# Layer 2 of a graph network: halves scored in another order, with part of each mask on GpSimd

### Which function is being tuned?

```
def _L1_gnn_ref(X, A, W, b, a_s, a_r):      # A: 6144 x 6144, mostly zero
    H = X @ W.T + b
    s = H @ a_s
    r = H @ a_r
    e = leaky_relu(A * s + A * r.T, negative_slope=0.2)
    masked = where(A > 0, e, -9e15)
    att = softmax(masked, axis=1)
    return att @ H
```

### What does the change do?

Halves are now scored in the order first half of slot 0, first half of slot 1, second half of slot 0, second half of slot 1. On VectorE the product of the next half stands between the leaky step and the maximum of this one, the second half's maximum starts from the first's, and the reduction that joined the two is gone. GpSimd makes the first 1024 of the 3072 columns of each mask, ScalarE the other 2048, from the third late half on. TensorE opens the PSUM banks for the next half before it turns the block and no longer after it. ScalarE's order within a step changes as well: the mask comes first and the exponentials behind a copy.

```diff
...
+        HALVES = 2 * SLOTS1
+
+        def half_at(i, h):
+            h, i = h % HALVES, i + h // HALVES
+            return i, 2 * (h // 4) + h % 2, h % 4 // 2
...
-            for q in range(NQ):
+            def first_columns(n):
+                i, s, c = half_at(0, n)
+                pool.wait_ge(half_full[s][c], 16 * len(LOADS[c]) * (i + 1))
+                pool.wait_ge(half_max, n - 3)
+                pool.tensor_scalar(mask[n % 4][:, 0:LW], slot[s][:, c * HALF:c * HALF + LW], 0.0, None,
+                                   ALU.is_le).then_inc(first_masked, 1)
+
+            def add_residual(q):
                 pool.wait_ge(fin_scaled, q + 1)
                 pool.wait_ge(xm_loaded, 16 * (q + 1))
                 pool.tensor_tensor(fin, fin, x1_in, ALU.add).then_inc(fin_out, 1)
+
+            for n in range(EH + 2, 2 * NT + 8):
+                if n < 2 * NT:
+                    first_columns(n)
+                if n % 4 == 3 and n >= 11:
+                    add_residual(n // 4 - 2)
...
-                act.activation(mask[buf][:], slot[s][:, c * HALF:(c + 1) * HALF], ACT.Relu,
+                a = 0 if isinstance(n, int) and n < EH + 2 else LW
+                act.activation(mask[h % 4][:, a:], slot[s][:, c * HALF + a:(c + 1) * HALF], ACT.Relu,
                                scale=STEEP, bias=ones[:]).then_inc(mask_ready, 1)
...
+            def step(i, h, first=False, fresh=False, masked=False, ahead=True):
+                q = 2 * i + h // 4 - 1
+                v = 3 * (h % 4)
+                if ahead and not masked:
+                    masks(i, h + 1)
+                if not (first and v == 0):
+                    evacuate1(q, v - 1, first)
+                exps(i, h - 3, fresh)
+                if v == 0:
+                    if ahead:
+                        relus(i, h + 1)
+                    evacuate1(q, 0, first)
+                else:
+                    evacuate1(q, v, first)
+                    if ahead:
+                        relus(i, h + 1)
+                evacuate1(q, v + 1, first)
+                if v == 0 and not first:
+                    copy_sums(q - 1, h // 4 % 2)
+                if h % 4 == 1 and not first:
+                    scale_out(q - 1, h // 4 % 2)
...
-                    pe.wait_ge(exp_done, 2 * (c + 1) if first else 2 * (2 * q + 1) + c + 1)
+                    pe.wait_ge(exp_done, 4 * q + 2 * (c + 1))
...
                 for v in range(VU):
+                    n = 4 * q + 5 + v // 3
+                    more = not last or n < 2 * NT
+                    if v % 3 == 0 and more:
+                        open_leaky(n)
                     turn1(q, qs, v, first)
                     if v == 0 and not first:
                         gather1(q - 1, 1 - qs, VU - 1)
                     if v >= 1:
                         gather1(q, qs, v - 1)
-                    n = 4 * q + 5 + v // 3
-                    if not last or n < 2 * NT:
-                        if v % 3 == 0:
-                            open_leaky(n)
-                        if v % 3 == 1:
-                            add_r(n, (v // 3 + 1) % 2)
+                    if v % 3 == 1 and more:
+                        add_r(n, (v // 3 + 1) % 4 // 2)
...
+                if not (isinstance(n, int) and n < EH + 2):
+                    vec.wait_ge(first_masked, n - EH - 1)
...
-                vec.tensor_tensor_reduce(half, half, mask[buf][:], 1.0, LOWEST, ALU.subtract, ALU.max,
-                                         maxes[:, s, c:c + 1]).then_inc(half_max, 1)
+                if c:
+                    vec.wait_ge(half_max, n - 1)
+                met(vec)
+                vec.tensor_tensor_reduce(half, half, mask[h % 4][:], 1.0, maxes[:, s, 0:1] if c else LOWEST, ALU.subtract,
+                                         ALU.max, maxes[:, s, c:c + 1]).then_inc(half_max, 1)
...
-            def row_max(i, s):
-                vec.wait_ge(half_max, nth(i, s, 1) + 1)
-                vec.tensor_reduce(top[:], maxes[:, s, 0:4 if isinstance(i, int) and i == 0 and s < EARLY else 2], AX.X, ALU.max).then_inc(top_ready, 1)
-                vec.wait_ge(top_ready, SLOTS1 * i + s + 1)
-                vec.tensor_scalar(negmax[:, s:s + 1], top[:], -1.0 / UNIT, None, ALU.mult).then_inc(max_ready, 1)
+            def row_max(i, h):
+                n = HALVES * i + h
+                _, s, c = half_at(i, h)
+                vec.wait_ge(half_max, n + 1)
+                vec.tensor_scalar(negmax[:, s:s + 1], maxes[:, s, c:c + 1], -1.0 / UNIT, None, ALU.mult).then_inc(max_ready, 1)
...
-            def step(i, s, first):
-
-                q = 2 * i + s // 2 - 2
-                if s % 2 == 0 and not first:
-                    finish(q, s // 2)
-                score(i, s, 0)
-                score(i, s, 1)
-                row_max(i, s)
+            def step(i, h, first=False, ahead=True):
+                score_leaky(i, h)
+                if ahead:
+                    score_product(i, h + 1)
+                score_max(i, h)
+                if h % 4 == 0 and not first:
+                    finish(2 * i + h // 4 - 2, h // 4)
+                if h % 4 >= 2:
+                    row_max(i, h)
```

More of the change, by code:

```diff
@@ L288, in build @@
         mask_ready = sem("mask_ready")
+        first_masked = sem("first_masked")
         sums_copied = sem("sums_copied")
@@ L527, in seed_next, with masks @@
                     load_carry(g + 1)
-            def masks(i, s, c):
-                i, s = at_slot(i, s)
-                n = nth(i, s, c)
+            def masks(i, h):
+                n = HALVES * i + h
+                i, s, c = half_at(i, h)
                 act.wait_ge(half_full[s][c], 16 * len(LOADS[c]) * (i + 1))
@@ L535, in masks @@
                     act.wait_ge(half_max, n - 3)
-                buf = n % 4 if isinstance(n, int) else (2 * s + c) % 4
-                act.activation(mask[buf][:], slot[s][:, c * HALF:(c + 1) * HALF], ACT.Relu,
+                a = 0 if isinstance(n, int) and n < EH + 2 else LW
+                act.activation(mask[h % 4][:, a:], slot[s][:, c * HALF + a:(c + 1) * HALF], ACT.Relu,
                                scale=STEEP, bias=ones[:]).then_inc(mask_ready, 1)
@@ L542, in epilogue @@
                 if g == NG - 2:
-                    masks(0, 0, 1)
-                    masks(0, 1, 1)
+                    masks(0, 2)
+                    masks(0, 3)
                 ln_seed(epi_act, epi_vec, g, "out", estat)
@@ L569, in _, with relus @@
                 if NG - 4 <= g < NG - 2:
-                    masks(0, g - (NG - 4), 0)
+                    masks(0, g - (NG - 4))
             copy_acc(NG - 1)
-            def relus(i, s, c):
-                i, s = at_slot(i, s)
-                n = nth(i, s, c)
+            def relus(i, h):
+                n = HALVES * i + h
+                i, s, c = half_at(i, h)
                 act.wait_ge(leaky_opened, n - EH + 1)
@@ L581, in relus, with exps @@
                                bias=s08_col[:, bass.ds(SLOTS1 * i + s, 1)]).then_inc(relu_ready, 1)
-            def exps(i, s, c, first):
-                i, s = at_slot(i, s)
+            def exps(i, h, fresh=False):
+                q = 2 * i + h // 4
+                i, s, c = half_at(i, h)
                 act.wait_ge(max_ready, SLOTS1 * i + s + 1)
-                if c == 0 and not first:
-                    act.wait_ge(fin_vec.sem, fin_vec.at(2 * i + s // 2 - 2, "total"))
+                if h % 4 == 0 and not fresh:
+                    act.wait_ge(fin_vec.sem, fin_vec.at(q - 2, "total"))
                 half = slot[s][:, c * HALF:(c + 1) * HALF]
@@ L591, in exps, with evacuate1 @@
                                accum_out=sums[:, s, c:c + 1]).then_inc(exp_done, 1)
-            def evacuate1(i, s, v, first):
-                i, s = at_slot(i, s)
-                n = (2 * i + s // 2) * VU + v
+            def evacuate1(q, v, first=False):
+                n = q * VU + v
                 act.wait_ge(probs_turned, n + 1)
@@ L615, in scale_out @@
                 mm.then_inc(fin_scaled, 1)
[L617 to L629, removed]
-                    if ahead:
[L631 to L638, removed]
+            def step(i, h, first=False, fresh=False, masked=False, ahead=True):
[7 more added lines that the diff above has]
+                if v == 0:
+                    if ahead:
+                        relus(i, h + 1)
[9 more added lines that the diff above has]
+                    scale_out(q - 1, h // 4 % 2)
             last = NG - 1
             epi_exp(last)
-            masks(0, 2, 0)
+            masks(0, EH)
             ln_seed(epi_act, epi_vec, last, "out", estat)
-            relus(0, 2, 0)
-            masks(0, 2, 1)
+            relus(0, EH)
+            masks(0, EH + 1)
             seed_next(last)
@@ L649, in _ @@
             epi_r(last)
[L650 to L655, removed]
-            with act.Fori(1, NI - 1) as i:
[L657 to L662, removed]
+            exps(0, 0, True)
```

(60 more changed lines are left out.)

### What did one profiled run look like?

How to read it: one execution, slowest core, us unless ns; L and a number is a source line. 1 busy time by engine, 2 the same in 40 slices (tenths; PEclk the granted TensorE clock), 3 DMA queues, 4 the chain that set the end, 5 groups by cost and what they waited for, 6 DMA issues and landing times.

```text
span 1581.1 us, 19906 instructions
## 1 busy us (share of the span) xinstructions
PE 1467.9 (93%) x6685; PEld 1049.8 (66%) x6685; DVE 1230.7 (78%) x1875; ACT 1024.3 (65%) x1009; POOL 24.2 (2%) x35
## 2 busy tenths in 40 slices
PE   5999999999999995799999999999999999999998
PEld 3555544444444442688888888888888887888887
DVE  5666454544544769999999999999999999999990
ACT  3333100000000222899999999999999999999994
POOL 0000000000000000000000000000000000000000
PEclk9999999999999997799999999999999999999999
DMA  7999888888899976244444444444444454444410
GB/s 251 303 305 299 304 307 314 304 312 309 309 349 387 343 266 226 80 164 167 166 166 166 167 166 166 167 168 167 172 170 173 170 173 169 173 170 170 168 35 11
DMA packets 113611, 338.07 MB, mean 214 GB/s; under 512 B 8864, under 2 KB 58016, under 8 KB 95136
## 3 DMA queue, kind: packets, MB, share of 16 engines
q1 hardware_dynamic: 81888, 312.36, 56.5%
q10 hardware_dynamic: 31680, 25.17, 4.8%
HBM read 321.77 MB, written 15.73 MB: 213 GB/s over the span
## 4 chain that ended last, share of the span: by engine, by line
PE 33%; ACT 27%; DVE 19%; issue 19%; DMA 2%; ACTq 1%; DVEq 0%; POOLq 0%; POOL 0%; SPq 0%
PE psum L716 19%; ACT mask L537 10%; ACT probT L600 8%; PE psum L827 7%; ACT psum L580 3%; DVE early L1196 3%; ACT early L590 3%; PE psum L818 2%; DVE early L1205 2%; DMA scratch<-in_x_dram 2%; ACT stage L590 1%; DVE moments L872 1%; DVE early L1184 1%; DVE scratch L1060 1%; ACT scratch L475 1%
## 5 line engine op out<-in xcount | busy, mean ns | idle before, releaser
L827 PE MATMUL psum<-probT,feats 128*128 128x256 f32 x2304 | 559.6, 386 | 56.2 <-ACT probT L600 56.2
L716 PE MATMUL psum<-ring_mem,gated 128*128 128x512 f32 x1152 | 509.0, 594 | 1.0 <-DVE gated L1007 1.0
L827 PEld LDWEIGHTS psum<-probT,feats 128*128 128x128 f32 x2304 | 414.7, 190 | 129.2 <-ACT probT L600 82.9
L716 PEld LDWEIGHTS psum<-ring_mem,gated 128*128 128x128 f32 x1152 | 216.8, 191 | 247.9 <-issue 244.6
L600 ACT ACTIVATE probT<-psum 128x1024 f32<-128x1024 f32 x288 | 302.4, 1050 | 16.3 <-PE psum L818 16.3
L1205 DVE CUSTOM_DVE_ANT_0 stage<-stage,mask 128x3072 f32<-128x3072 f32 x48 | 161.2, 3359 | 9.1 <-DVE stage L1196 9.1
L818 PE MATMUL psum<-ident,early 128*128 128x128 f32 x1152 | 151.1, 275 | 7.7 <-ACT early L590 7.7
L1205 DVE CUSTOM_DVE_ANT_0 early<-early,mask 128x3072 f32<-128x3072 f32 x44 | 147.8, 3359 | 8.2 <-DVE early L1196 8.2
L818 PEld LDWEIGHTS psum<-ident,early 128*128 128x128 f32 x1152 | 134.7, 141 | 25.7 <-issue 10.3
L818 PE MATMUL psum<-ident,stage 128*128 128x128 f32 x1152 | 149.5, 273 | 0.1
L818 PEld LDWEIGHTS psum<-ident,stage 128*128 128x128 f32 x1152 | 133.1, 140 | 17.8 <-issue 2.1
(11 more groups left out here) (115 smaller groups left out, 1114.0 us busy)
## 6 DMA issues: line engine op xcount, KB each, us to landing
ring_mem<-in_adj_cols_dram SPq DMA_DIRECT2D x144, 1024.0 KB, 5.9
early<-in_adj_dram SPq DMA_DIRECT2D x72, 768.0 KB, 5.6
stage<-in_adj_dram SPq DMA_DIRECT2D x72, 768.0 KB, 5.5
early<-in_adj_dram SPq DMA_DIRECT2D x72, 256.0 KB, 3.1
stage<-in_adj_dram SPq DMA_DIRECT2D x72, 256.0 KB, 3.1
scratch<-carry ACTq DMA_DIRECT2D x12, 768.0 KB, 7.9
carry<-scratch ACTq DMA_DIRECT2D x12, 512.0 KB, 9.5
scratch<-in_x_dram SPq DMA_DIRECT2D x12, 256.0 KB, 9.2
```

The lines of the kernel that those rows point to most:

```text
L716: mm = pe.matmul(acc0[g % 3], gated[:, c * CB + j, :], slot0[:, j, :], start=c == 0 and j == 0, stop=c == NC - 1 and j == CB - 1)
L827: mm = pe.matmul(acc1[qs], feats[:, blk, :], probT[v % 2][:, j * 2 * P:(j + 1) * 2 * P], start=blk == 0, stop=blk == NT - 1)
```

### How long did it take before?

| what | value |
|---|---|
| time, median of 3 | 1589.97 us |
| the profiled execution's own time | 1582.95 us |
| its span | 1581.1 us |
| TensorE busy | 1467.9 us (93%) |
| VectorE busy | 1230.7 us (78%) |
| ScalarE busy | 1024.3 us (65%) |
| GpSimd busy | 24.2 us (2%) |
| mean granted TensorE clock | 0.988 of full speed |
| masks on ScalarE (3072 columns) | 96, 2.88 us each |
| VectorE in layer 2: maximum (3072 columns) | 92, 3.36 us each |
| VectorE in layer 2: product, leaky (2048 columns) | 92 of each, 2.35 and 2.28 us |

### What happened to the run time?

The edit cost 3.2% of the run time.

The changed kernel takes 1638.43 us (median of four runs, 1636.02 to 1644.3) against 1589.18 us for the kernel before beside it: a ratio of 1.0316, with a 95% interval of 1.0283 to 1.0348. It is slower, and the time lies above the range that was given.

A forecast was written before the change was run, and what follows sets the result against it. VectorE was taken to bound layer 2: a pair falls from 38.99 to about 37.7 us, GpSimd's masks add 0.6, giving 38.3; 24 x 0.7 = 17 us less makes 1573 us, 8 times in 10 between 1549 and 1616 us.

The forecast's parts named there:

- VectorE sets the pace: In layer 2 VectorE was taken as the limit, busy 287 of 300 us against 281 for TensorE.
- ScalarE sheds some 3.8 us a pair and then no longer binds; TensorE stays just below: ScalarE loses a third of four 2.88 us masks a pair; TensorE, busy 36.5 us a pair, stays just below VectorE.
- The gain on VectorE: Gaps ahead of the maximum, joining reductions and earlier banks leave VectorE's chain, bringing a pair from 38.99 to about 37.7 us.
- the 0.2 us: Estimated saving a pair on VectorE from PSUM banks opened earlier.
- GpSimd's cost: Four masks a pair at 1.2 us each, most beside VectorE's PSUM step, were charged 0.6 us a pair.
- The strongest way to slower: Two or three masks a pair stop VectorE 1.2 us each, 3 us against 1.3 gained: 1631 us; slower overall had 0.35.

### Why was the prediction wrong?

The main cause of the slowdown is the place of the exponentials in ScalarE's order. In the changed kernel they stand behind the mask and a copy, right ahead of the block of transposes that needs them. TensorE idled 89.6 us for them, by the page, against 7.8 us ahead of the same transposes before, and its granted clock fell to 1.2 GHz after some of these waits: between 700 us and the last row maximum it fell 19 times, and in the kernel before not once. ScalarE works in four steps a pair, one for each half. With the exponentials moved forward in two of these steps, and nothing else, the time fell from 1638.4 to 1608.2 us, and the clock no longer fell. The second cause is GpSimd's mask, which was hidden behind the first: cutting it to 8 columns (which leaves part of the masking out) changed nothing in the changed kernel (1637.6 us), but brought 1608.2 down to 1565.6 us once the exponentials had been moved.

Point by point:

- "VectorE sets the pace" was right for the kernel before (287 of 300 us busy, a pair in 39 us) and wrong for the one after. Cutting GpSimd's mask to 8 columns made VectorE's steps shorter, by 15.4 us in 300, and its waits for the banks in PSUM longer by 15.9 us, and the time stayed. TensorE's time adds up instead: 36.5 us of work a pair as before, 3.7 us of waits for the exponentials (89.6 us over 24 pairs) and 0.7 us more of busy time (1484.0 less 1467.9 us, over 24 pairs) make 40.9 us, and 40.98 was measured. Before, TensorE had idled 2.7 us a pair too (64.0 us in all), but in time that VectorE left it.
- The step that failed is "ScalarE sheds some 3.8 us a pair and then no longer binds; TensorE stays just below". ScalarE did shed its work: in the stretch from 1000 to 1300 us it is busy 260 us in place of 295. But busy time was compared with busy time, and the order of the instructions, which the diff showed, wasn't followed. Each engine fell idle because of where an instruction stood, not because of how much it had to do. One maximum had been known for 21 us when its exponentials began.
- The new order was counted as a gain alone. It can be one, but not as built: with the new orders kept and the masks made by ScalarE alone, as before the change, the kernel took 1790.0 us, 1.1249 of before.
- The gain on VectorE was sized well only for a kernel that wasn't built yet. The prediction took 1.1 us a pair off for the gaps ahead of the maximum and the joining reductions, and 0.2 us for banks opened earlier, and came to 37.7 us. With the exponentials moved and 8 columns on GpSimd a pair took 38.10 us (0.98 us less than before, where 1.3 were forecast), and the kernel 1565.6 us, 0.9844 of the time before. In the changed kernel itself the 0.2 us had the wrong sign: VectorE's waits for the banks rose from 3.3 to 12.6 us in 300.
- GpSimd's cost was charged with 0.6 us a pair, in the belief that a mask takes 1.2 us and that most would lie beside the step that reads PSUM, which lasts 1.28 us. A mask took 2.77 us at its shortest, so none fits beside that step. In the changed kernel's stretch from 1000 to 1300 us the product took 0.06 to 0.19 us more on average than with 8 columns, and the maximum 0.4 us, where a mask that it met in full cost 0.77 to 0.85 us. With the exponentials moved it was 1.83 us a pair (39.93 less 38.10), three times the charge. This term alone more than cancels the gain: the kernel with the exponentials moved and the full mask is at 1.0095 of before.
- The strongest way to slower was named as GpSimd stopping VectorE, at 1631 us. The time came near to that, by chance and not by that way: without the stops the changed kernel is as slow. The mechanism itself is real, and in the old order it does cost time: the old kernel with nothing but the split of the mask took 1623.6 us, 1.0207 of before.

The Trainium skill, in "SBUF — State Buffer", Who interferes with whom, says that a VectorE instruction with two SBUF inputs contends with a GpSimd instruction that reads SBUF. The traces agree: the product and the maximum were held, in the old order the leaky step too (2501 ns in place of 2281), and the step with one operand in PSUM kept its 1.28 us. The same page, in SBUF: two separate sides, has the first comer keep the ports for its whole instruction. The traces differ: the mask's record is 2.77 us long at its shortest, and it held VectorE for at most 0.85 us at a time. What it does in the rest of its record no run here shows.

What stays open: with the new order of the halves a pair's first maximum is known one step later, and ScalarE takes the last of a pair's exponentials one step (three blocks) later than before, in the very step whose block needs it. ScalarE's order also put the exponentials behind the copy and, in the second half's step, behind the mask. Only this was undone. Whether the later step costs something by itself, what the earlier opening of the banks is worth, and how much of the 49 us is due to the lower clock alone, wasn't tried.

### What carries over to other kernels?

When a change reorders several engines, follow one item (here one tile's exponentials) from the moment when its input is known to the moment when the next engine needs it, and count what the in-order engine does in between: busy shares told nothing of the 3 us of mask and copy that decided here. A cost that can be taken away without effect isn't harmless; it may be the second limit, and it takes a run with both removed to see it (1637.6 and 1608.2 us with one removed, 1565.6 with both). Work moved to GpSimd is best put beside VectorE's steps that read at most one operand from SBUF, if it is short enough; that wasn't tried here, where such a step lasts 1.28 us and a mask at least 2.77.

### What did the hardware show that was not expected?

- TensorE's granted clock fell here after idle times of less than 2 us, in an engine busy 273.7 of 300 us. After 1.82 us it was 0.59 over the next 4.2 us; after another wait of 1.76 us in the same trace it stayed at 1.00. With the exponentials moved in the second half's step alone it was 0.60 over 4.3 us after two waits of 0.83 and 0.81 us. With masks on ScalarE alone it was 0.85 over 300 us.
- GpSimd's mask of 128 x 1024 fp32 values into bytes took 2.77 us at its shortest, where ScalarE needs 2.0 us for 2048 columns. Its median was 3.13 us in the slots named early and 4.14 us in those named stage, since it also waits for VectorE. In the changed kernel with 8 columns one took 0.23 us at its shortest and 3.3 us at its longest.
- A mask held VectorE for 0.77 to 0.85 us where the two met in full (product 2.35 to 3.12 or 3.19 us, maximum 3.36 to 4.19), much less than the mask's own record.
